# Dense experts' rows turned in attention's tail, equal pieces, four up banks, last stage by quarters, PV in one piece

## The diff under test

- **Turns**: seven of the eight dense turns go into attention's tail (every second step from 257 on, the seventh at step 271), the last one stays among the pieces, after up part 0 of block 1. DVE copies the high part and subtracts from the same PSUM bank (`copy_x1`); ACT's copies and POOL's subtractions of these seven are gone. The last one is made as before (`copy_last` on ACT, `cut_last` on POOL).
- **Pieces**: for blocks 0 to 3 a piece is one up part and one down part (`PIECES`); blocks 4 to 6 have half ups and half downs as before; from block 7 on a whole up and a whole down. Two pieces run already at step 279 (EARLY_PIECES), before the last batch's job "y". From block 7 on the four up parts have four banks. Sparse turns come after the last up part of the block before. Between the one-hot products of groups 0 and 1 and their numbers no piece stands any more. ORDER has the sparse blocks of experts 2 to 5 one or two places earlier.
- **Power**: for batches 14 and 15 the exponential of the gates is a power of e on POOL over 128x16 values instead of ACT's exponential; `gate_rows` of the last batch moves from the first to the fourth iteration.
- **One-hots**: DVE splits the slots of group 0, makes its one-hots, then splits the others; `number(0)` comes before `one_hot(1, 1)`.
- **Last stage**: SP waits for the scatters alone; POOL adds a quarter when its own two dense blocks are done; DVE takes the statistics of quarters 0 and 1 between the last three blocks' work. The loads go to `probs` instead of `hT_flat`.
- **PV** in one piece: both j at step 4g + 17, and `copy_o` at 30 instead of 32.
- Stores of the last two batches have a semaphore of their own, for which ACT waits only before dense block 7.

```diff
-PV_STEP, O_STEP, POWER_STEP, GATE_STEP = (LAG + 5, LAG + 7), 32, 56, 62
+PV_STEP, O_STEP, POWER_STEP, GATE_STEP = (LAG + 5, LAG + 5), 30, 56, 62
-TURN_STEP = {(BATCHES - 1) * HEADS + 36: 0, (BATCHES - 1) * HEADS + 39: 1}
+TURN_STEP = {STEPS + 1: 0, STEPS + 3: 1, STEPS + 5: 2, STEPS + 7: 3, STEPS + 9: 4, STEPS + 11: 5, STEPS + 15: 6}
+EARLY_PIECES = STEPS + 23
+ON_ACT = BATCHES - 2
...
+    pieces = []
+    for i in range(n + 1):
+        if i < FINE:
+            parts = [((f,), (f,)) for f in range(4)]
+        elif i < PAIRED:
+            parts = [part for at in (0, 2) for part in (((at, at + 1), ()), ((), (at, at + 1)))]
+        else:
+            parts = [(range(4), ()), ((), range(4))]
+        pieces += [list(items(i, fs, cs)) for fs, cs in parts]
...
+    return f % 2 if i < PAIRED else (0, 1, 5, 6)[f]
...
+            def copy_x1(c):
+
+                at = slice(512 * c, 512 * (c + 1))
+                dve.wait_ge(turned, c + 1)
+                if c == 0:
+                    dve.wait_ge(second_full, 32 * (PAIRS - 1))
+                v.tensor_copy(x1T_hi[:, at], ps_turn).then_inc(x1_hi_made, 1)
+                dve.wait_ge(x1_hi_made, c + 1)
+                v.tensor_tensor(x1T_lo[:, at], ps_turn, x1T_hi[:, at].bitcast(F32), ALU.subtract).then_inc(x1_lo_made, 1)
...
-                pool.wait_ge(powered, b + 1)
+                if b < ON_ACT:
+                    pool.wait_ge(powered, b + 1)
+                else:
+                    g.tensor_tensor(neg_lg[:], euler[:], neg_lg[:], ALU.pow).then_inc(neg_made, 1)
+                    pool.wait_ge(neg_made, 2 * b + 2 - ON_ACT)
...
                 if kind == "d":
                     pe.wait_ge(rows_made, 4 * c + 4)
                     if c:
-                        pe.wait_ge(x1_full_made, c)
+                        pe.wait_ge(x1_lo_made, c)
...
-            for group, after in ((0, 1), (1, 1)):
+            for group in range(2):
                 for part in range(HOT_PARTS[group]):
                     products(group, part)
-                pieces(1)
                 numbers_of(group)
-                pieces(1)
+                pieces(2)
...
-            pool.wait_ge(dense_done, QUADS)
             for q in range(4):
                 pool.wait_ge(f_in[q], 16)
+                pool.wait_ge(dense_done, 2 * q + 2)
...
+            end = len(ORDER) + 1
+            blocks(PAIRED, end - 2)
+            statistics(0)
+            blocks(end - 2, end - 1)
+            statistics(1)
+            scales(0)
+            blocks(end - 1, end)
+            statistics(2)
+            scales(1)
+            statistics(3)
+            scales(2)
             scales(3)
```

More of the change, by code:

```diff
@@ L61, with pieces_of, items, up_bank @@
 TURN_NUMBER = {block: i for i, block in enumerate([("d", 6, c) for c in range(QUADS)] + SPARSE_BLOCKS)}
+def pieces_of(n):
+    def items(i, fs, cs):
+        if i < n:
+            for f in fs:
+                yield "up", (i, f)
+                if (i, f) in TURNS_AT:
+                    yield "turn", TURNS_AT[(i, f)]
+        for c in cs if i else ():
+            yield "down", (i - 1, c)
+    pieces = []
[7 more added lines that the diff above has]
+        pieces += [list(items(i, fs, cs)) for fs, cs in parts]
+    return pieces
+PIECES = pieces_of(len(ORDER))
+def up_bank(i, f):
+    return f % 2 if i < PAIRED else (0, 1, 5, 6)[f]
+def bank_users():
+    last, before = {}, {}
+    for i in range(len(ORDER)):
+        for f in range(4):
+            bank = up_bank(i, f)
+            before[(i, f)], last[bank] = last.get(bank), (i, f)
+    return before
+UP_BEFORE = bank_users()
 LAG = 12
@@ L698, in _ @@
                 cut_w1(i + 1, e)
[L699 to L707, removed]
+            for b in range(BATCHES - 3, BATCHES):
+                normalise_rows(b)
+            cut_w1(3, 0)
+            cut_last()
+            cut_w1(4, 1)
             def gather(e):
@@ L1116, in _, with pieces @@
+            pieces_done = Count()
+            def pieces(n):
+                for piece in PIECES[pieces_done.value:pieces_done.value + n]:
+                    pieces_done.next()
+                    for kind, what in piece:
+                        if kind == "up":
+                            up(*what)
+                        elif kind == "down":
+                            down(*what)
+                        else:
+                            turn(what)
             for step in range(LAST_STEP + 1):
@@ L1171, in piece @@
-            def piece(number):
-                i, part = divmod(number, 4)
-                if i == len(ORDER):
-                    if part in (0, 1):
-                        down(i - 1, (2 * part, 2 * part + 1))
-                    return
-                if part % 2 == 0:
-                    up(i, (part, part + 1))
-                elif i:
-                    down(i - 1, (part - 1, part))
-                if part < 2 and (i, part) in TURNS_AT:
-                    turn(TURNS_AT[(i, part)])
@@ L1185, in _ @@
-            pieces_done = Count()
-            def pieces(n):
-                for _ in range(n):
-                    if pieces_done.value < 4 * len(ORDER) + 2:
-                        piece(pieces_done.value)
-                        pieces_done.next()
-            pieces(1)
             pe.wait_ge(lg_made, BATCHES)
@@ L1650, in scales, with statistics @@
                                     ALU.mult).then_inc(f_done_too, 1)
-            for q in range(4):
+            def statistics(q):
                 for t in range(QT * q, QT * (q + 1)):
```

264 lines of the change are left out of this document (131 added, 133 removed), and 3 rows, old and new, of the table ORDER.

## What the kernel has to compute

```
q = x @ Wq + bq;  latent = x @ Wl + bl;  k = latent @ Wk + bk;  v = latent @ Wv + bv   # 16 heads of 8
attn = softmax(q k^T / sqrt(8));  out = (attn v) @ Wo + bo
x1 = layernorm(x + out)
S = sigmoid(x1 @ Wg).T                      # 8 experts, 4096 tokens
G, I = top_k(S, 1024)                       # each expert takes its 1024 best tokens
hid = gelu(x1[I] @ W1[e] + b1[e]);  y = (hid @ W2[e] + b2[e]) * G      # 128 -> 512 -> 128
out = layernorm(x1 + scatter_add(y at I))
```

## Where the time went without the edit

| | us |
|---|---|
| median of 3 runs | 554.55 (553.56 to 557.77) |
| the profiled execution, its own time | 556.5 |
| the profiled execution, its span | 554.9 |
| mean granted TensorE clock in it | 0.928 of full speed |
| PE busy | 484.7 (87%) |
| DVE busy | 330.1 (59%) |
| ACT busy | 306.5 (55%) |
| POOL busy | 269.3 (49%) |

### Its profile

One profiled execution on the slowest core, in us unless ns is written; L12 is line 12 of the kernel. 1 busy time (PEld: TensorE's weight loads), 2 busy tenths in 40 slices (PEclk: granted clock), 3 DMA queues, 4 the chain that ended last, 5 costly groups with the idle time before them and its releaser, 6 DMA issues.

```text
span 554.9 us, 10906 instructions
## 1 busy us (share of the span) xinstructions
PE 484.7 (87%) x3910; PEld 382.1 (69%) x3911; DVE 330.1 (59%) x860; ACT 306.5 (55%) x603; POOL 269.3 (49%) x364
## 2 busy tenths in 40 slices
PE   5899999999999999999975986679999999999600
PEld 4677676766766677677643876568999999989600
DVE  5577676766768667677625868822324553332354
ACT  3277767767777677767763442333545444443225
POOL 9360435324353242532333112473878687877770
PEclk9599999999999999999995887969999999999955
DMA  3422123382323422232021000011433243323365
GB/s 87 79 67 74 43 60 93 103 172 70 79 70 83 93 55 78 51 73 60 22 79 40 1 19 21 6 46 49 68 70 34 45 53 71 40 46 33 34 151 152
DMA packets 48605, 35.65 MB, mean 64 GB/s; under 512 B 5704, under 2 KB 43624, under 8 KB 48552
## 3 DMA queue, kind: packets, MB, share of 16 engines
q1 hardware_dynamic: 39656, 28.18, 20.3%
q0 software_dynamic: 8448, 6.49, 8.5%
q10 hardware_dynamic: 448, 0.28, 0.3%
HBM read 12.46 MB, written 9.57 MB: 40 GB/s over the span
## 4 chain that ended last, share of the span: by engine, by line
PE 78%; DVE 7%; DMA 5%; POOL 4%; issue 3%; ACT 2%; SPq 1%; ACTq 0%; POOLq 0%; DVEq 0%
PE banks L1166 16%; PE banks L1087 13%; PE banks L1050 12%; PE banks L1070 11%; PE banks L1152 4%; PE banks L1154 4%; PE banks L1153 4%; PE banks L1001 3%; PE banks L979 2%; PE banks L1025 2%; DVE v_stage L1446 2%; PE banks L1011 1%; PE banks L1017 1%; POOL summed L730 1%; PE banks L1113 1%
## 5 line engine op out<-in xcount | busy, mean ns | idle before, releaser
L1305 DVE TENSOR_REDUCE row_max<-banks 128x2 f32<-128x512 f32 x256 | 167.5, 680 | 54.2 <-PE banks L1050 53.1
L832 ACT ACTIVATE probs<-banks 128x512 f32<-128x512 f32 x256 | 140.7, 596 | 45.7 <-PE banks L1070 43.1
L1050 PE MATMUL banks<-k_pad,q_stack 96*128 96x256 f32 x512 | 120.8, 320 | 1.1 <-DMA k_pad<-k_lo 1.1
L889 ACT ACTIVATE hT_flat<-banks,b_cols 128x512 f32<-128x512 f32 x112 | 76.9, 687 | 72.2 <-PE banks L1154 70.7
L1166 PEld LDWEIGHTS banks<-w_buf,hT_flat 128*128 128x128 f32 x896 | 111.2, 197 | 3.8
L1166 PE MATMUL banks<-w_buf,hT_flat 128*128 128x128 f32 x896 | 113.4, 282 | 0.0
L1070 PE MATMUL banks<-q_stack,k_pad 100*128 100x256 f32 (+3 forms) x512 | 102.6, 283 | 0.9 <-DMA q_stack<-shift_t 0.9
L1050 PEld LDWEIGHTS banks<-k_pad,q_stack 96*128 96x128 f32 x512 | 81.6, 196 | 19.4 <-issue 17.1
L730 POOL DMA_INDIRECT summed<-v_flat,index x48 | 76.8, 1599 | 27.5 <-issue 12.8
L1087 PE MATMUL banks<-probs,v_flat 128*32 128x256 f32 x1024 | 81.6, 391 | 0.9
L1070 PEld LDWEIGHTS banks<-q_stack,k_pad 100*128 100x128 f32 (+3 forms) x512 | 79.1, 190 | 2.7 <-DMA q_stack<-shift_t 1.1
(11 more groups left out here) (224 smaller groups left out, 668.2 us busy)
## 6 DMA issues: line engine op xcount, KB each, us to landing
q_stack<-q_hi SPq DMA_DIRECT2D x32, 128.0 KB, 3.2
w_buf<-in_L_ffn_W SPq DMA_DIRECT2D x16, 256.0 KB, 3.2
k_pad<-k_hi SPq DMA_DIRECT2D x60, 64.0 KB
x_table<-rows SPq DMA_DIRECT2D x16, 136.0 KB, 2.5
rows<-in_L_attn_x SPq DMA_DIRECT2D x8, 256.0 KB, 3.1
q_stack<-q_lo SPq DMA_DIRECT2D x16, 128.0 KB, 3.3
summed<-rows SPq DMA_DIRECT2D x16, 128.0 KB, 2.7
hT_flat<-summed SPq DMA_DIRECT2D x4, 512.0 KB, 6.0
```

What stands on the lines that cost most here:

```text
L832: s.activation(probs[:, h % 8], ps_second[:, h % 2], ACT.Exp, scale=SCALE).then_inc(exp_done, 1)
L889: s.activation(hT[:, i % 2, f], ps_up[:, f % 2], ACT.Gelu, bias=b1_cols[:, FBLK * e + f:FBLK * e + f + 1]).then_inc(gelu_done, 1)
L1050: mm = t_.matmul(ps_first[:, h % 3, i * SEQ:(i + 1) * SEQ], q_stack[0:ROWS_1, n % 2, side, t, i * P:(i + 1) * P], k_pad[0:ROWS_1, n % 2, c ...
L1305: v.tensor_reduce(row_max[:, c, 2 * t:2 * t + 2], ps_first[:, h % 3].rearrange("p (i j) -> p i j", i=2), AX, ALU.max).then_inc(first_free, 1)
```

## On the chip

The kernel now needs 2.9% less time.

The changed kernel takes 538.97 us (median of 4 runs, 537.02 to 542.47) against 555.63 of the kernel before (4 runs): ratio 0.9707, 95% interval 0.9637 to 0.9776. A second series on another occasion gave 535.61 us (6 runs) against 554.51 (17 runs), 0.9684 (0.9652 to 0.9716). I had forecast 533 us, a gain of 21.8 us; it is 16.7, or 18.9 in the second series.

The account below looks back on a forecast made before the run. PE bounds attention; later the scatter chain is as long as PE's blocks, so both must move. 9 (PV) + 16.7 (after the search) - 3.9 (search's end later) = 21.8 gained: about 533 us, range 518 to 546.

Parts of the forecast that it names:

- PV in one piece: Attention: joining the two PV pieces saves 0.29 per group, less stalls of 0.7 and 0.5: 1.1 a pair, 9 over eight.
- Tail: Attention's end: last averages some 5.5 us later, two subtractions gone saves some 2.6, so the search starts 3 later.
- Search: Threshold search after attention: 32.9 us in sum, about 1 more than before.
- the power's 2.1 us: Search: POOL's power of sixteen columns costs 2.7 us beside DVE's first iterations; 2.1 added to the stage.
- a cold start: Search: 3 us added to the thirteen iterations' 26.5 because PE's pieces are not hidden at 1.2 GHz.
- One-hot stage and gathers: Between search and blocks: first indices 13.0 after the search's end, gathers 16.4 earlier, block 7's up 16.8 earlier.
- Blocks: PE's blocks and the scatter chain: PE waits 5.4 for expert 4's rows; last-stage loads, after the scatters, 19.5 earlier.
- Last stage: Kernel's end: DVE's last block outputs stand between the statistics, adding 2.8: 31.0 us instead of 28.2.
- Rival B: Attention: nothing binds behind PE, 19 instead of 9, and the power near its lower bound: 521 us; chance 0.18.
- C: Attention: four-step runs eat PV's gain, stall of 0.29 in each group: 542 us, 545 with low one-hot clock; chance 0.16.
- D: Attention: S waits for an exponential behind ACT's copies; slower if stall passes 0.49 a group, 562 us at 0.6; chance 0.04.
- E: As a rival: slow gathers beside DVE's one-hots leave the first scatter as late as before, PV gives nothing: 555 us; chance 0.05.

Follow-up runs that it names:

- after_again: The changed kernel run once more, unaltered, in a second series beside the kernel before: 535.61 us, ratio 0.9684 to the kernel before.
- the late order: Sparse blocks of experts 4 and 5 one place later in the order, against the changed kernel: 536.2 us, 0.967 of the kernel before.

## Afterwards

### Why the prediction came out as it did

Times in us. The search's end E is 327.80 before, 324.86 after and 320.82 in after_again.

| | before | after | after_again | forecast |
|---|---|---|---|---|
| a pair in attention (mean of 4 to 6) | 33.02 | 32.14 | 32.13 | 31.9 |
| search's first count to E | 31.9 | 29.7 | 28.4 | 32.9 |
| first indices, from E | 18.7 | 13.0 | 13.0 | 13.0 |
| first gather, from E | 29.5 | 14.2 | 14.2 | 13.1 |
| block 7's up, from E | 53.0 | 36.2 | 37.4 | 36.2 |
| first scatter, from E | 61.5 | 44.7 | 45.9 | 44 |
| last down's end, from E | 194.9 | 186.9 | 186.1 | 181.4 |
| loads of the last stage, from E | 199.0 | 183.1 | 182.4 | 179.4 |
| end of the span, from E | 227.1 | 213.9 | 213.2 | 210.4 |
| last stage | 28.1 | 30.8 | 30.9 | 31.0 |

The forecast was right in its direction, its range and its largest term. Up to E it had 5.1 us of gain (9 - 3.9), the profile after shows 327.8 - 324.9 = 2.9; after E it had 16.7, and 13.3 came. In after_again E comes 4.0 earlier than in the profile after, and this is not more gain of the change: 1.2 is an earlier first exponential (28.4 us, 29.6), 1.5 the third pair, and 1.3 the search, whose fourth iteration takes 3.07 us instead of 4.40. The last is given back in the one-hot stage, where PE waits 2.77 us before the numbers of group 1 and runs at a granted clock of 0.66 from 340 to 345: from the first count to block 7's up are 65.9 and 65.7 us.

**Step "PV in one piece": mechanism right, size too large.** The sum said 1.1 for a pair and 9 over eight. A pair won 0.88. Both halves of the term were too large: PE's idle time in 33 us went from 0.10 to 0.75, so 0.65 against my 0.7 + 0.5, and what a group saves is (0.88 + 0.65) / 8 = 0.19 and not 0.29. The groups of the two profiles say the same: PE's 1024 PV records are busy for 81.6 us before and 69.4 after, 12.2 / 64 = 0.19. The price of a run of sixteen from single rows of the timeline was too coarse for a difference of two rows. The stall is where I put it, in a run of steps with no job in it: as PE's timeline of the changed kernel has it:

```profile
165.99 0.41 PE L1117 MATMUL banks<-q_stack,k_pad 98*128 98x256 f32 x2
166.24 0.40 PE L1097 MATMUL banks<-k_pad,q_stack 96*128 96x256 f32 x2
166.47 0.40 PE L1117 MATMUL banks<-q_stack,k_pad 98*128 98x256 f32 x2
166.71 0.40 PE L1097 MATMUL banks<-k_pad,q_stack 96*128 96x256 f32 x2
167.18 0.47 PE L1117 MATMUL banks<-q_stack,k_pad 99*128 99x256 f32 x2
```

From S to S are 0.48, and then 0.71: 0.23 of waiting. In the third pair nothing was gained (34.19 us before, 35.80 after, 34.29 in after_again), and the cause was not in my text: it is the 1.9 us wait for the row of maxima behind the weight loads (0.9 in the kernel before), which the spread loads take away. And the last batches give back 0.6 to 1.2. By the medians one piece is worth 3.4 us alone and 5.0 in the changed kernel without the loads' stall, up to the search in the profiles 4.7 and 5.6. Whether it is the other steps of the tail that make these two differ was not tried.

**Tail.** The last averages come 39.0 us after the last pair's first exponential (292.81 - 253.79) and came 33.6 after it before (290.84 - 257.29): 5.5 later, as worked out. From the averages to the first count are 2.35 us instead of 5.0: 2.7 less, as worked out.

**Search: the step that failed.** It was to become 0.9 us longer and became 2.2 shorter (3.6 in after_again). I had put the power's 2.1 us on DVE's path. It is not: see the rows above and the run with ACT's exponential. The 3 us for a cold start, too, came to 1.83. The 1.2 for the three subtractions is about what they took: 0.2, 0.3 and 1.0.

**One-hot stage and gathers.** Each step came within 1.2 us, the indices to a tenth. That block 7's up did so too in the profile after is in part luck: the terms of that step, 34.3 less 7, 2.2 and 1.3, give 23.8 and not the 23.2 of the text, so E+36.8, and after_again has 37.4. That POOL's queue set the start of the gathers before is read from the earlier trace rows; in the changed kernel the one late turn shows it by experiment: 9.7 us for a change that moves 0.6 us of PE's work.

**Blocks.** The wait of 5.4 before expert 4's rows is there with 5.10. Missing in the sum was what comes behind it: the down at the low clock, 2.0 more, and the wait of 0.76 before expert 2's rows. These make PE's last down late. The loads, which were 3.7 us later than forecast, follow the chain of scatters, whose first was 0.7 late: 507.95 - 369.53 = 138.4 us, 136.5 in after_again, 137.5 before, 135.4 in my sum. I had taken 2 us off for two waits, 2.03 and 2.54 in the trace before. The first went, and with it the 2. The second, before expert 5's scatter, grew to 3.37, in both profiles of the changed kernel for DVE's `v_flat` (L1616), the output of PE's blocks that the hole had made late. With PE in time (the late order) it is 2.58, for the landing of the scatter before it. So the hole costs the chain 0.8 there. And the last 32 gathers took 32.4 us in the profile after instead of 30.9 (31.2 in after_again, so this part differs between executions). That is the failed term after E: 2.3 of the 3.0 us.

**Last stage.** 2.65 longer, forecast 2.8, and for the reason given: 28.4 with the outputs first and PE in time.

The forecast's reading that nothing behind the attention is slowed by the semaphore of late stores or by four banks was not tested by itself. Nor were the new piece sizes, the order of the one-hots, DVE's part in the turns or the earlier places of experts 2 and 3; what each of them gives of the 13.3 us after E is open. Rival B (19 in attention) is excluded by the pairs, C by them too; D's stall of 0.49 a group is six times what was measured (0.65 / 8 = 0.08). E is excluded by the first scatter, at E+44.7 and not E+61.5.

### What to carry to other kernels

Look first at what stands at the head of an in-order queue when its operands are ready: one subtraction of 2 us whose input came late held 137 us of indirect DMAs back by 10 to 11 us, and it was invisible in any share of busy time. A program order that mixes work waiting for the end (statistics) with work that could be done long before must be checked on both sides: when PE's last block ended 6 us earlier, nothing came of it until DVE's outputs were moved ahead. And a difference of a few tenths in a step that recurs 64 times should be taken from a stretch of many steps, not from two rows.

### What the runs showed of the hardware

- A power of 128x16 on POOL took 2.93 us and did not lengthen DVE's small operations beside it (0.23, as alone); subtractions of 128x512 of 1.28 us lengthened them to 0.45, 0.53 and 1.23. The page "SBUF — State Buffer" of the Trainium skill, under "Who interferes with whom", has the port pair that GpSimd and VectorE share held by whoever issues first, for its whole instruction; the subtractions agree, the power does not show it, and the measurement decides.
- POOL's gathers beside DVE's one-hot operations took up to 1.97 us each instead of 0.94: 12.8 us for the first eight (335.0 to 347.8 in after_again), 10.1 for eight later ones (407.0 to 417.1).
- Six loads of 256 KB issued together delay a small DMA that PE needs: 0.9 us of wait in the kernel before, 1.9 in the changed one. Whether the clock falls behind it differs between executions of one kernel (0.58 from 120 to 124 us in one of the changed kernel, 1.00 in the other).
- After PE had waited 5.1 us its granted clock was 0.50 for 5 us (443 to 448), 1.00 before the wait, and 32 matmul records took 5.78 instead of 3.74 us.
